# State-space layer, cross-attention and experts on one core: banks for the out products and the variance, keys split earlier, last sums inverted in place

## The chip, the cores and the metric

The kernel runs on one core of a Trainium2 chip (trn2), as one program. The metric is the device time of one execution in microseconds (us). A core has four engines that compute, each with its own queue of instructions: TensorE (PE; its weight loads are shown as PEld) writes its products into eight banks of PSUM, VectorE (DVE), ScalarE (ACT) and GpSimd (POOL, which reads no PSUM). A fifth, SyncE (SP), only issues transfers (DMA). The engines wait for each other through semaphores that the kernel sets by hand.

## The reference

It is one decoder layer in float32 for `x` of 8 x 256 tokens with 512 channels, in three sub-layers, each on a normalised `x` and added to it:

```python
x = x + _L0_attn_ref(_layernorm(x), ...)       # state-space layer, 32 heads of 128
x = x + _L0_xattn_ref(_layernorm(x), ctx_2048, ctx_2048)
x = x + _L0_ffn_ref(_layernorm(x), ...)        # 4 experts
```

In the state-space layer every head has an in-projection for its inner channels and one for its gate, a causal convolution of 4 taps with a silu, decay matrices from cumulative sums, a product `y` with them, and a multiplication by the silu of the gate. The result `h` of four heads (a group) is divided by its root mean square, and an out-projection brings all groups back to 512 channels:

```python
h32 = y * jax.nn.silu(gate.astype(jnp.float32))
g = h32.reshape(b, s, I // gs, gs)
var = jnp.mean(g * g, axis=-1, keepdims=True)
h32 = (g * jax.lax.rsqrt(var + EPS)).reshape(b, s, I)
return norm_w * h32 @ out_proj_w.T
```

The cross-attention takes queries from `x` and both keys and values from `ctx_2048`, with scores between channels (512 x 512 for each of 8 heads of 32 tokens), a softmax, and the product with the values.

## The kernel before, in words

Matmuls with full precision are made of three fp32r products: an operand is split into a high part (a copy that rounds, on ScalarE) and a low part (the operand less its high part, a subtraction, mostly on GpSimd), and high x high, high x low and low x high are summed in PSUM.

The program has the phases `constants`, `state_inputs`, `state_space`, `cross_attention` and `experts`, with a barrier of all engines between them. The change touches two.

`state_space` runs R = 16 rounds `g` (a group of four heads in a half of the tokens) of NS = 8 steps `s`, one step for each head and each 512 tokens. `k = 8 g + s` numbers the steps. Every engine has its own program, written out step by step in a fixed order, and the work of one head runs through several steps like through a pipeline:

- TensorE in step k (line 915 and on): the in-projection of step k into `b_hs[s % 2]`, the turning of step k-1's `xs` into `b_turn`, an out product of the plan `EARLY`, the gate projection of step k-1 into `b_gate`, the `y` product of step k-2 into `b_y` (lines 940 and 942), then the variance where `STATS` has one (steps 2 and 6), then an out product of the plan `TILES`.
- The out product `project` (line 897) multiplies the four heads' `h` of 128 tokens by their out weights, in 12 matmuls into one bank `b_out`. A unit `u` (a round's four heads on 512 tokens) has NT = 4 such tiles. VectorE reads the tile, multiplies it by the inverse root mean square and adds it to `acc` (`add`, line 1102). Tile 0 of a unit's first half is made in step 7, tiles 1 and 2 in step 0, tile 3 in step 1. The other unit's tiles come in steps 2 to 5.
- `statistics` (line 877) sums the squares (`sqsum`) over the channels by four matmuls into the first columns of `b_hs[1]`. VectorE reads them into `vare` (line 1144), and GpSimd raises that to the power -1/2 (line 1060).
- ScalarE in step k: the first tap `cb` (line 995), then `h_hi` and the square of step k-3 (1004, 1008), the decay exponents of step k-1 (983, 1027), `xs`' tanh (1018), the gate's tanh (1023), and last the high parts of the weights that the plan `SPLITS` gives to steps 0, 1, 5, 6 and 7.
- GpSimd in step k: the low parts of these weights (1049), `rstd`, then `h_lo` (1064) and the sum of squares (1072, 1078) of step k-2.
- VectorE in step k: three more taps (1114), `xt` (1125), `xs` (1131), an early `add`, `sg` (1137), `vare`, the skip and the gating of step k-2 (1154, 1159), the mask of the decay matrix (1164), then `add`.
- SP in step k: the decay rows `csl` for step k+2, the `cbt` of a new half, the raw weights of `SPLITS`.

Behind the last round each engine has a tail of a few steps without new heads. There SP loads two tiles of query rows (from the new `x`) and two of key rows (from `ctx`), which are normalised (the queries), split and stored to memory as `query_hi`, `query_lo`, `key_hi` and `key_lo`, so that attention can begin.

`cross_attention` runs 16 steps, one for each 128 tokens. In step k, TensorE makes 16 score tiles for the maxima of step k (line 1453, read by VectorE's maximum, line 1622), and 16 transposed score tiles of steps k-1 and k-2 (line 1466), which ScalarE exponentiates (line 1557), and multiplies these by the values (1479) and by ones (1490) for the sums. The tiles come from `stack_q` and `stack_k`, which are loaded from the split parts in memory (`strips`, line 1309). Queries and keys of step k+2 are loaded, split (`high` on ScalarE, line 1530; `low` on GpSimd, line 1404) and stored in step k. The sums of step k-3 are on 32 partitions' worth of equal rows, so SP stores one row per head to memory (1335), loads them spread over the partitions (1340), VectorE inverts that 128x16 tile (1613), SP stores it (1346) and loads it back as broadcast rows (1353), and GpSimd multiplies the values by them and adds the residual (1421, 1426). A tail of four steps does this for the last tiles.

The order within the queues is all written out by hand, and no planner takes part.

Of the kernel before, what the change touches and what calls it, by code (L numbers as in the profile page):

```python
# [5 lines left out]
F32 = mybir.dt.float32  # L6
# [6 lines left out]
P = 128  # L13
# [633 lines left out]
def state_space(nc, sh):  # L647
# [11 lines left out]
    RING = 4  # L659

# [10 lines left out]
    with ExitStack() as ctx:  # L671
# [12 lines left out]
        xs = sb("xs", [P, 4, CHUNK], F32)  # L684
# [43 lines left out]
        k_rows, k_hi = [csl[:, i, :] for i in range(2)], [csl[:, 2 + i, :] for i in range(2)]  # L728
        q_ld, k_ld = [sem(f"q_rows_loaded{i}") for i in range(2)], [sem(f"k_rows_loaded{i}") for i in range(2)]
        xstat_ok, xvare_ok, xrstd_ok = sem("q_stats_done"), sem("q_variance_ready"), sem("q_rstd_ready")  # L730
        xn_ok, qhi_ok, qlo_ok = sem("q_normalised"), sem("q_hi_ready"), sem("q_lo_ready")
        khi_ok, klo_ok, part_st = sem("k_hi_ready"), sem("k_lo_ready"), sem("parts_stored")
# [22 lines left out]
        def slot_of(kind, t):  # L755
            return nth(kind, t, 0) % RING

# [18 lines left out]
        with nc.Block() as block:  # L776

            @block.sync
            def _(sp):
# [51 lines left out]
                def step(g, s, first=False, last=False, tail=False):  # L831
# [28 lines left out]
                sp.wait_ge(fall_ok, NFALL * NS * R)  # L860
                for i in range(nx):
                    sp.dma_start(k_rows[i], sh.d_ctx[i * P:(i + 1) * P, :]).then_inc(k_ld[i], 16)
                for to, ok, hi, lo in ((sh.d_k, klo_ok, k_hi, k_rows), (sh.d_q, qlo_ok, q_hi, q_rows)):
                    for i in range(nx):
                        sp.wait_ge(ok, i + 1)
                        for part, tile in enumerate((hi[i], lo[i])):
                            sp.dma_start(to[part][i * P:(i + 1) * P, :], tile).then_inc(part_st, 16)
                sp.wait_ge(part_st, 64 * nx)

            @block.tensor  # L870
            def _(pe):
                def statistics(k, u):

                    pe.wait_ge(sum_ok, HPG * (u + 1))
                    pe.wait_ge(conv_ok, 3 * k)
# [5 lines left out]
                def project(g, u, s, i, tail=False):  # L881
# [1176 lines left out]
```

## Time and profile before

| | us |
|---|---|
| median of 3 runs | 2174.16 |
| lowest and highest | 2173.77, 2178.09 |
| the profiled execution | 2172.05 |
| its span | 2170.3 |

| engine | busy us | share of the span |
|---|---|---|
| TensorE matmul | 2029.4 | 94% |
| TensorE weight load | 1545.8 | 71% |
| VectorE | 1465.9 | 68% |
| ScalarE | 1258.8 | 58% |
| GpSimd | 886.8 | 41% |

A profile is of one execution, and its busy times are an average over phases with different limits. A matmul is shown from its start to its modelled end and overlaps the next, so starts tell more than durations. "Idle before" is the time in which the engine had nothing to do ahead of an instruction, with the instruction that released it.

### The profile page before, as it was taken

What the parts mean: (1) busy time and instruction counts of PE and PEld (TensorE: products, weight loads), DVE (VectorE), ACT (ScalarE), POOL (GpSimd) and SP (SyncE); (2) the same over time, 40 slices, a digit from 0 to 9 for tenths busy, and PEclk for the clock granted to TensorE, in tenths of its full rate; (3) what the DMA queues carried; (4) which work ended last, traced back from release to release, by engine and by line L of the source; (5) the groups of instructions that cost most, each with busy time, mean ns of one, the idle gap of its engine ahead of it and who ended that gap; (6) DMA issues with size and microseconds to landing.
All of it is one profiled execution on the core that took longest, in us unless ns stands there. A gap on an engine that the chain in (4) does not pass through costs nothing. (4 is left out here: it accounts for less than half of the span.)

```text
span 2170.3 us, 28737 instructions
## 1 busy us (share of the span) xinstructions
PE 2029.4 (94%) x9864; PEld 1545.8 (71%) x9864; DVE 1465.9 (68%) x2205; ACT 1258.8 (58%) x2499; POOL 886.8 (41%) x691
## 2 busy tenths in 40 slices
PE   5898978999999999999999999999996899995898
PEld 4676867888888888888888888888884333331677
DVE  5787866777766776777776776777674777761653
ACT  3455547566666665665665765765661577774432
POOL 1233333453553543543553543644543123321542
PEclk9999999999999999999999999999998799998899
DMA  4142224131232221235421223221214768853433
GB/s 159 51 151 76 85 96 150 54 83 55 58 101 88 60 77 56 63 127 160 122 73 44 74 81 91 81 66 46 84 44 119 207 188 226 221 158 93 147 94 101
DMA packets 197839, 222.97 MB, mean 103 GB/s; under 512 B 17984, under 2 KB 124608, under 8 KB 197440
## 3 DMA queue, kind: packets, MB, share of 16 engines
q1 hardware_dynamic: 197264, 220.36, 34.5%
q8 instruction: 80, 1.31, 0.3%
q10 hardware_dynamic: 432, 0.79, 0.2%
q14 instruction: 63, 0.52, 0.1%
HBM read 176.53 MB, written 44.56 MB: 102 GB/s over the span
## 5 line engine op out<-in xcount | busy, mean ns | idle before, releaser
L1114 DVE SCALAR_TENSOR_TENSOR s_cb<-b_hs,convp,s_cb 128x510 f32<-128x510 f32 (+2 forms) x384 | 286.8, 747 | 328.0 <-ACT s_cb L995 317.8
L1064 POOL TENSOR_TENSOR s_h_lo<-s_hf,s_h_hi 128x512 fp32r<-128x512 f32 x128 | 170.1, 1329 | 399.0 <-ACT s_h_hi L1004 398.8
L995 ACT ACTIVATE s_cb<-b_hs,convp 128x512 f32<-128x512 f32 x128 | 99.3, 776 | 327.0 <-PE b_hs L173 319.3
L1622 DVE TENSOR_REDUCE x_mx<-x_b_s 128x1 f32<-128x512 f32 x256 | 168.3, 685 | 86.6 <-PE x_b_s L1453 86.2
L983 ACT ACTIVATE s_lm<-s_csl,cs 128x128 f32<-128x128 f32 x512 | 199.8, 390 | 0.0
L1557 ACT ACTIVATE x_pt<-x_b_t 128x512 f32<-128x512 f32 x256 | 148.6, 597 | 75.4 <-PE x_b_t L1466 71.7
L1049 POOL TENSOR_TENSOR s_w_lo<-s_raw,s_w_hi 128x512 fp32r<-128x512 f32 x64 | 98.9, 1565 | 144.5 <-ACT s_w_hi L964 144.5
L897 PE MATMUL s_b_out<-s_o_hi,s_h_hi 128*128 128x512 f32 x504 | 149.5, 419 | 6.8 <-DVE acc L1102 6.8
L940 PE MATMUL s_b_y<-s_lm,s_xt 128*128 128x256 f32 x512 | 152.3, 379 | 0.0
L1453 PEld LDWEIGHTS x_b_s<-x_stack_k,x_stack_q 96*128 96x128 f32 x256 | 51.3, 201 | 136.2 <-DVE x_mx L1622 103.8
L1453 PE MATMUL x_b_s<-x_stack_k,x_stack_q 96*128 96x512 f32 x256 | 123.6, 491 | 24.8 <-DMA x_stack_k<-key_hi 13.8
L1049 POOL TENSOR_TENSOR s_o_lo<-s_raw,s_o_hi 128x512 fp32r<-128x512 f32 x64 | 85.2, 1345 | 132.7 <-ACT s_o_hi L973 132.7
L1164 DVE TENSOR_TENSOR s_lm<-s_lm,s_cbt 128x768 f32<-128x768 f32 x128 | 138.1, 1079 | 0.9 <-ACT s_lm L1027 0.9
L897 PE MATMUL s_b_out<-s_o_lo,s_h_hi 128*128 128x512 f32 x504 | 136.4, 392 | 0.0
L897 PE MATMUL s_b_out<-s_o_hi,s_h_lo 128*128 128x512 f32 x504 | 135.7, 391 | 0.0
L1018 ACT ACTIVATE s_xs<-s_cb 128x512 f32<-128x512 f32 x128 | 80.7, 631 | 82.9 <-DVE s_cb L1114 82.9
L1078 POOL TENSOR_TENSOR s_sqsum<-s_sqsum,s_sq 128x512 f32<-128x512 f32 x96 | 123.5, 1286 | 0.0
L897 PEld LDWEIGHTS s_b_out<-s_o_lo,s_h_hi 128*128 128x128 f32 x504 | 95.1, 189 | 22.1
L1027 ACT ACTIVATE s_lm<-s_lm 128x768 f32<-128x768 f32 x128 | 108.4, 847 | 4.1
L897 PEld LDWEIGHTS s_b_out<-s_o_hi,s_h_lo 128*128 128x128 f32 x504 | 94.6, 188 | 21.8
L1102 DVE SCALAR_TENSOR_TENSOR acc<-s_b_out,s_rstd,acc 128x512 f32<-128x512 f32 x126 | 94.3, 748 | 22.5 <-PE s_b_out L897 22.5
L1137 DVE SCALAR_TENSOR_TENSOR s_sg<-s_sg,s_b_gate 128x512 f32<-128x512 f32 x128 | 87.2, 681 | 32.2 <-ACT s_sg L1023 32.2
(250 smaller groups left out, 5085.1 us busy)
## 6 DMA issues: line engine op xcount, KB each, us to landing
s_csl<-decay_rows SPq DMA_DIRECT2D x128, 256.0 KB, 3.7
s_raw<-in_winT SPq DMA_DIRECT2D x124, 256.0 KB, 4.2
s_raw<-in_woutT SPq DMA_DIRECT2D x64, 256.0 KB, 4.2
cbt_rows<-b_cbt SPq DMA_DIRECT2D x16, 768.0 KB, 4.1
s_cbt<-cbt_rows SPq DMA_DIRECT2D x32, 384.0 KB, 5.1
b_raw<-in_winT SPq DMA_DIRECT2D x36, 256.0 KB, 4.9
x_stack_q<-query_hi SPq DMA_DIRECT2D x32, 256.0 KB, 5.9
m_raw<-in_gu SPq DMA_DIRECT2D x32, 256.0 KB, 3.1
```

The source lines that it names most:

```text
L897: mm = pe.matmul(out_bank(s, tail)[:, :], a[:, q, j, t], b[:, j, :], start=(m == 0 and j == 0), stop=(m == 2 and j == HPG - 1))
L940: pe.matmul(b_y[:, t:t + S], xt[:, s2 % 2, 2 * b, :], lm[:, s2 % 2, b, 0:S], start=(b == 0), stop=False, skip_group_check=True)
L983: act.activation(lm[:, s1 % 2, b, c * P:(c + 1) * P], csl[:, s1 % 4, at:at + P], ACT.Relu, bias=col, scale=-1.0).then_inc(fall_ok, 1)
L1027: act.activation(m, m, ACT.Exp, scale=-1.0).then_inc(exp_ok, 1)
L1049: pool.tensor_tensor(w, src, hi.bitcast(F32), ALU.subtract).then_inc(lo_ok, 1)
L1064: pool.tensor_tensor(h_lo[:, s2 // HPG, s2 % HPG, :], hf[:, s2 % 2, :], h_hi[:, s2 // HPG, s2 % HPG, :].bitcast(F32), ALU.subtract).then_i ...
L1078: pool.tensor_tensor(sqsum[:, :], sqsum[:, :], sq[:, :], ALU.add).then_inc(sum_ok, 1)
L1114: dve.scalar_tensor_tensor(out=o, in0=two(b_hs[s % 2][:, :])[:, :, 0:S - d], scalar=sh.convp[:, bass.ds(j, 1), CTAPS - 1 - d], in1=o, op0= ...
L1164: dve.tensor_tensor(m, m, cbt[:, s1, :], ALU.mult).then_inc(m_ok, 1)
L1453: pe.matmul(b_s[m % 2][:, :], stack[0][0:PK, s, i, j * P:(j + 1) * P], stack[1][0:PK, s, i, :], start=True, stop=True).then_inc(s_ok, 1)
L1557: act.activation(pt[:, i, h, :], bank(m)[:, :], ACT.Exp, scale=SCALE).then_inc(exp_ok, 1)
L1622: dve.tensor_reduce(mx[:, j, i:i + 1], b_s[m % 2][:, :], AX_X, ALU.max).then_inc(max_ok, 1)
```

## The change

In `state_space`:

- `b_out` becomes two banks, and tile i of a unit goes to bank i % 2. A tile waits for the add of the tile two before it. The variance gets a bank `b_var` of its own, so `statistics` waits only for VectorE's reading of the variance before, and the next in-projection no longer waits for `vare`. That fills all eight banks.
- In the tail the last two tiles of the last unit go to `b_gate` and `b_turn`. Before, the second and third did.
- `xs` is a ring of 3 instead of 4.
- The keys of all 16 tiles are split here, in halves of 256 columns: one in step 2 and one in step 4 of each round, through a tile `kpart` with one place for the rows (and low part) and one for the high part. SP loads a half in steps 0 and 3, when the stores of the last one have landed, ScalarE copies it at the end of steps 2 and 4, GpSimd subtracts at the end of its steps 2 and 4, and SP stores both parts in steps 3 and 5. The split of two key tiles behind the last round goes.

In `cross_attention`:

- Loads, split and stores of keys go, and with them the wait of the key strips for the stores.
- The last tile's sums take no way through memory: VectorE inverts the whole 128x512 tile in two halves, and GpSimd scales and adds each half, which SP stores. The tails are one step shorter.

```diff
+    XS = 3
+    KEYS = (2, 4)
...
-        b_gate, b_turn, b_y, b_out = ps("b_gate"), ps("b_turn"), ps("b_y"), ps("b_out")
+        b_gate, b_turn, b_y, b_out = ps("b_gate"), ps("b_turn"), ps("b_y"), [ps("b_out0"), ps("b_out1")]
         b_hs = sh.b_hs
 
-        b_var = b_hs[1][:, 0:NT]
-
-        def out_bank(s, tail):
-
-            return {3: b_gate, 4: b_turn}.get(s, b_out) if tail else b_out
+        b_var = ps("b_var")[:, 0:NT]
+
+        def out_bank(s, i, tail):
+
+            return {4: b_gate, 5: b_turn}[s] if tail and s > 3 else b_out[i % 2]
...
+                    if s - 1 in KEYS:
+                        u, at = key_part(g, s - 1)
+                        sp.wait_ge(klo_ok, u + 1)
+                        for part in range(2):
+                            sp.dma_start(sh.d_k[part][at], kpart[:, 1 - part, :]).then_inc(k_st, 16)
+                    if s in (0, 3):
+                        u, at = key_part(g, KEYS[s // 3])
+                        after(sp, k_st, 32 * u)
+                        sp.dma_start(kpart[:, 0, :], sh.d_ctx[at]).then_inc(k_ld, 16)
...
-                def statistics(k, u):
+                def statistics(u):
 
                     pe.wait_ge(sum_ok, HPG * (u + 1))
-                    pe.wait_ge(conv_ok, 3 * k)
+                    after(pe, vare_ok, u)
...
-                    after(pe, acc_ok, NT * u + i - (min(s - 2, 2) if tail and s > 2 else 0))
-                    if tail and s == 3:
+                    if tail and s == 4:
                         pe.wait_ge(sg_ok, NS * R)
-                    if tail and s == 4:
+                    elif tail and s == 5:
                         pe.wait_ge(xt_ok, NS * R)
+                    else:
+                        after(pe, acc_ok, NT * u + i - 1)
...
-                        if stats(g, s - 1, first) is not None:
-                            pe.wait_ge(vare_ok, stats(g, s - 1, first) + 1)
...
-                        if known(first, s, 4):
-                            act.wait_ge(skip_ok, k - 3)
-                        act.activation(xs[:, s % 4, :], cb[:, :], ACT.Tanh).then_inc(tanh_ok, 1)
+                        if known(first, s, XS):
+                            act.wait_ge(skip_ok, k - XS + 1)
+                        act.activation(xs[:, k % XS, :], cb[:, :], ACT.Tanh).then_inc(tanh_ok, 1)
...
+                        if s in KEYS:
+                            u, _ = key_part(g, s)
+                            act.wait_ge(k_ld, 16 * (u + 1))
+                            act.activation(kpart[:, 1, :].bitcast(F32R), kpart[:, 0, :], ACT.Copy).then_inc(khi_ok, 1)
...
+                    if not tail and s in KEYS:
+                        u, _ = key_part(g, s)
+                        pool.wait_ge(khi_ok, u + 1)
+                        a = kpart[:, 0, :]
+                        pool.tensor_tensor(a.bitcast(F32R), a, kpart[:, 1, :], ALU.subtract).then_inc(klo_ok, 1)
...
                     if more:
-                        low(1, *ahead(g, s, 2))
                         invert(*ahead(g, s, 2))
...
+                p = LAST % 2
+                pool.wait_ge(pv_rd, LAST + 1)
+                pool.wait_ge(o_st[p], 16 * (LAST // 2))
+                for i in range(2):
+                    c = slice(i * E // 2, (i + 1) * E // 2)
+                    pool.wait_ge(recip_ok, LAST + i + 1)
+                    pool.tensor_tensor(o[:, p, c], pv[:, p, c], rsum[:, p, c], ALU.mult).then_inc(scaled_ok, 1)
+                    pool.wait_ge(scaled_ok, LAST + i + 1)
+                    pool.tensor_tensor(o[:, p, c], o[:, p, c], sh.acc[:, LAST - HT, c], ALU.add).then_inc(o_ok, 1)
...
-                        if j == 1 and more:
-                            high(1, *ahead(g, s, 2))
...
-                straight(step, NS, ROUNDS, 3)
+                straight(step, NS, ROUNDS, 2)
+                p = LAST % 2
+                dve.wait_ge(sum_rd, LAST + 1)
+                dve.wait_ge(scaled_ok, LAST - 1)
+                for i in range(2):
+                    c = slice(i * E // 2, (i + 1) * E // 2)
+                    dve.reciprocal(rsum[:, p, c], ssum[:, p, c]).then_inc(recip_ok, 1)
```

## Rows read from the trace of the kernel before

**Rows 1.** Windows of state-space and attention stages: busy by engine, PEclk, DMA share, GB/s.

```profile
324.00:1664.40 1340.40, 1315.43 (x6376) 1098.39 (x6376) 940.36 (x1319) 838.90 (x1759) 635.37 (x481) 0.99 0.27 81
1664.40:1998.40 334.00, 295.90 (x1600) 113.30 (x1600) 207.60 (x412) 213.21 (x380) 84.60 (x75) 0.92 0.67 181
```

**Rows 2.** Waits of TensorE's matmuls: us in total, times, longest.

```profile
PE x_b_s L1453 <- DMA x_stack_k<-key_hi: 13.8, 1, 13.8
...
PE s_b_out L897 <- DVE acc L1102: 6.8, 15, 1.2
...
PE b_hs L173 <- DVE s_vare L1144: 5.6, 16, 0.3
```

**Rows 3.** Timeline of TensorE, steps 6 to 0 of a round, step 2, tail: start, us, instruction.

```profile
1037.84 0.95 PE L877 MATMUL b_hs<-onesf,s_sqsum 128*128 128x1 f32 x8
1039.14 1.16 PE L173 MATMUL b_hs<-x_hi,s_w_hi 128*128 128x512 f32 x4 [0.35 <-DVE s_vare L1144]
...
1041.95 0.60 PE L921 MATMUL s_b_turn<-ident,s_xs 128*128 128x128 f32 x4
1042.30 1.18 PE L173 MATMUL s_b_gate<-x_hi,s_w_hi 128*128 128x512 f32 x4
...
1045.15 0.59 PE L940 MATMUL s_b_y<-s_lm,s_xt 128*128 128x256 f32 x2
...
1051.96 0.60 PE L921 MATMUL s_b_turn<-ident,s_xs 128*128 128x128 f32 x4
1053.08 1.20 PE L897 MATMUL s_b_out<-s_o_hi,s_h_hi 128*128 128x512 f32 x4 [0.53 <-DVE acc L1102]
...
1079.97 0.95 PE L877 MATMUL b_hs<-onesf,s_sqsum 128*128 128x1 f32 x8
1080.79 1.17 PE L897 MATMUL s_b_out<-s_o_hi,s_h_hi 128*128 128x512 f32 x4
...
1631.59 1.20 PE L897 MATMUL s_b_out<-s_o_hi,s_h_hi 128*128 128x512 f32 x4 [1.18 <-DVE acc L1102]
```

**Rows 4.** Timeline of VectorE in the same round.

```profile
1040.34 0.95 DVE L1164 TENSOR_TENSOR s_lm<-s_lm,s_cbt 128x768 f32<-128x768 f32 x1
...
1052.29 0.74 DVE L1102 SCALAR_TENSOR_TENSOR acc<-s_b_out,s_rstd,acc 128x512 f32<-128x512 f32 x1
```

**Rows 5.** Timelines of GpSimd and ScalarE, landing of decay rows (page, part 6), SP's waits.

```profile
1078.29 1.29 POOL L1078 TENSOR_TENSOR s_sqsum<-s_sqsum,s_sq 128x512 f32<-128x512 f32 x1
...
1089.16 1.04 POOL L1072 TENSOR_TENSOR s_sqsum<-s_hf 128x512 f32<-128x512 f32 x1
...
1106.55 0.78 ACT L995 ACTIVATE s_cb<-b_hs,convp 128x512 f32<-128x512 f32 x1 [3.98 <-PE b_hs L173]
...
s_csl<-decay_rows SPq DMA_DIRECT2D x128, 256.0 KB, 3.7
...
SPq L801 <- ACT s_lm L983: 972.6, 124, 10.8
```

**Rows 6.** Weight loads in attention's steps 7 and 14; the key copies: ns min/median/max.

```profile
1811.07 0.19 PEld L1466 LDWEIGHTS x_b_t<-x_stack_q,x_stack_k 128*128 128x128 f32 x1 [0.46 <-issue]
...
1934.37 0.19 PEld L1466 LDWEIGHTS x_b_t<-x_stack_q,x_stack_k 128*128 128x128 f32 x1 [0.43 <-issue]
...
L1530 ACT ACTIVATE x_k_hi<-x_rows_k x14: 630/632/632, 1676.3 to 1908.8; 128x512 fp32r<-128x512 f32 x14
```

**Rows 7.** Timelines of ScalarE and GpSimd at the end of attention.

```profile
1983.46 0.60 ACT L1544 ACTIVATE x_ssum<-x_b_sum 128x512 f32<-128x512 f32 x1 [0.26 <-PE x_b_sum L1490]
...
1984.30 1.26 POOL L1426 TENSOR_TENSOR x_o<-x_o,acc 128x512 f32<-128x512 f32 x1
...
1993.80 1.26 POOL L1426 TENSOR_TENSOR x_o<-x_o,acc 128x512 f32<-128x512 f32 x1
```

**Rows 8.** Groups of attention by form: busy us, mean ns of one, idle before.

```profile
L1613 DVE RECIPROCAL x_rfew<-x_few 128x16 f32<-128x16 f32 x16 | 3.9, 245 | 26.2 <-DMA x_few<-sum_rows 26.2
...
L1594 DVE TENSOR_SCALAR x_vare<-x_mv 128x1 f32<-128x1 f32 x14 | 2.1, 153 | 0.5
```

More of the change, by code:

```diff
@@ L896, in project @@
                         for j in range(HPG):
-                            mm = pe.matmul(out_bank(s, tail)[:, :], a[:, q, j, t], b[:, j, :],
+                            mm = pe.matmul(out_bank(s, i, tail)[:, :], a[:, q, j, t], b[:, j, :],
                                            start=(m == 0 and j == 0), stop=(m == 2 and j == HPG - 1))
@@ L947, in step @@
                     if u is not None:
-                        statistics(NS * R if tail else k, u)
+                        statistics(u)
                     for u, i in tiles(TILES, g, s, first):
@@ L1304, in strips @@
             for w in which:
-                if t >= 2:
-                    eng.wait_ge(part_st[w][s % 2], 2 * landed((g, s - 2), 2))
+                if w == 0 and t >= 2:
+                    eng.wait_ge(part_st[s % 2], 2 * landed((g, s - 2), 2))
                 for c in range(PARTS):
@@ L1317, in load_rows @@
                     at = placed(sp, t * P)
-                    for w in (0, 1) if t < HT else (1,):
+                    if t < HT:
                         if t >= 4:
-                            sp.wait_ge(lo_ok[w], t - 3)
-                        sp.dma_start(rows[w][:, s % 2, :], src[w][bass.ds(at, P), :]).then_inc(rows_ld[w][s % 2], 16)
+                            sp.wait_ge(lo_ok, t - 3)
+                        sp.dma_start(rows[:, s % 2, :], sh.d_x1[bass.ds(at, P), :]).then_inc(rows_ld[s % 2], 16)
                 def store_parts(g, s):
@@ L1357, in step @@
                     k = NS * g + s
-                    old = known(first, s, 3) and not (tail and s >= 3)
-                    if known(first, s, 4) and not (tail and s >= 4):
+                    old = known(first, s, 3) and not (tail and s >= 2)
+                    if known(first, s, 4) and not (tail and s >= 3):
                         load_inverses(back(g, s, 4, NS))
@@ L1381, in step @@
                         store_few(back(g, s, 3, NS))
-                    if known(first, s, 4) and not (tail and s >= 4):
+                    if known(first, s, 4) and not (tail and s >= 3):
                         g4, s4 = back(g, s, 4, NS)
@@ L1432, in step @@
                     if more:
-                        low(1, *ahead(g, s, 2))
                         invert(*ahead(g, s, 2))
-                    if known(first, s, 4) and not (tail and s >= 4):
+                    if known(first, s, 4) and not (tail and s >= 3):
                         scale(g, s, k, first)
                     if more:
-                        low(0, *ahead(g, s, 2))
+                        low(*ahead(g, s, 2))
                 pool.memset(mrow[:, :, :], 0.0).then_inc(mrow_set, 1)
-                straight(step, NS, ROUNDS, 4)
+                straight(step, NS, ROUNDS, 3)
+                p = LAST % 2
[7 more added lines that the diff above has]
+                    pool.tensor_tensor(o[:, p, c], o[:, p, c], sh.acc[:, LAST - HT, c], ALU.add).then_inc(o_ok, 1)
             @block.tensor
@@ L1565, in step @@
                         if j == 11 and more:
-                            high(0, *ahead(g, s, 2))
+                            high(*ahead(g, s, 2))
                         if known(first, s, 2) and not (tail and s >= 2):
@@ L1580, in statistics @@
                     if t < HT:
-                        dve.wait_ge(rows_ld[0][s % 2], landed((g, s - 2), 2))
-                    dve.bn_stats(stats[:, s % 2, :], rows[0][:, s % 2, :] if t < HT else
+                        dve.wait_ge(rows_ld[s % 2], landed((g, s - 2), 2))
+                    dve.bn_stats(stats[:, s % 2, :], rows[:, s % 2, :] if t < HT else
                                  sh.acc[:, t - HT, :]).then_inc(stat_ok, 1)
@@ L1623, in step @@
                                 max_ok, 1)
-                        if known(first, s, 3) and not (tail and s >= 3) and m == 13:
+                        if known(first, s, 3) and not (tail and s >= 2) and m == 13:
                             invert(g, s, first)
```

99 lines of the change are left out of this document (46 added, 53 removed).

## The prediction

> **What bounds the kernel now.** I read the windows by stage first: the state-space stage and the attention stage hold 1674.4 of the 2170.3 us, and in the former TensorE is busy for 1315.4 of 1340.4 us while every other engine is below 71% [rows 1]. Then the list of what TensorE waited for [rows 2], and then the timeline of TensorE through one round [rows 3], because a busy share cannot tell which idle stretch is real. The state-space stage is a stream of matmul groups that lie end to end, with two holes per round. Only what closes those holes, or shortens the two ends of attention where nothing overlaps, can move the time. The profiled execution took 2172.05 us (span 2170.3), which is 2.1 below the median of the three runs, 2174.16. I sum against the span and take the sum off the median.
>
> **Part 1: a bank of its own for the variance.** In step 6 of a round the four variance matmuls write into bank 1 of `b_hs`, so the next step's in-projection must wait until VectorE has read them. From the start of the variance group to the next group it takes 1039.14 - 1037.84 = 1.30 us. In step 2 the same group is followed by an out product without a wait: 1080.79 - 1079.97 = 0.82 [rows 3]. The hole is 0.48 us, and the wait list has it 16 times [rows 2]: 16 x 0.48 = 7.7 us. The new wait, for VectorE's previous read of the variance bank, looks back half a round and never binds.
>
> **Part 2: two banks for the out products.** At step 0 the second out tile of a unit follows the first with little between, and with one bank it waits until VectorE has added the first. From turn to the next group it is 0.35 us where nothing waits (1042.30 - 1041.95) and 1053.08 - 1051.96 = 1.12 here, of which 0.53 is shown as idle; so a hole costs 0.24 more than its idle time [rows 3]. The list has 6.8 us of it, 15 times [rows 2]: 6.8 + 15 x 0.24 = 10.4 us, the last of them in the tail with 1.18 us of idle [rows 3]. VectorE did that add at 1052.29 [rows 4]; with two banks the tile two places later waits for it, which stands behind the gate projection and the y product, so that wait is long over.
>
> What is late next? TensorE arrives 0.5 us earlier at step 7 and 0.8 earlier at step 0. Its tightest input there is the masked decay product, ready at 1040.34 + 0.95 = 1041.29 [rows 4], taken at 1045.15 [rows 3]: 3.9 us of slack. The sum of squares is closer: GpSimd ends it at 1078.29 + 1.29 = 1079.58 [rows 5], TensorE wants it at 1079.97 [rows 3]. But that chain starts at ScalarE behind the in-projection of the same step, so it moves with TensorE. I give back nothing. Ring of three instead of four for `xs`: ScalarE's tanh then waits for VectorE's skip add of three steps before, which stands ahead of the convolution that the tanh waits for anyway: zero.
>
> **Part 3: the keys.** 16 tiles of keys were split in attention (14) and at the end of the state-space stage (2). Now 32 half tiles are split inside the rounds. Each adds one load, one ScalarE copy, one GpSimd subtraction and two stores on SP's queue. A copy of 128x512 takes 0.63 us [rows 6], so a half takes 0.32 to 0.63; a GpSimd operation of 128x512 takes 1.26 [rows 7], so a half takes 0.63 to 1.26, taken at 0.70 since a whole-width operation is mostly its columns. That is 32 x 0.45 = 14 us of ScalarE and 22 us of GpSimd work in 1340 us. ScalarE puts it at the end of steps 2 and 4; before its next operation it sits idle, for 3.98 us behind step 4 [rows 5], so the copy is covered, and would cost its own length if it weren't. The subtraction stands in GpSimd's steps 2 and 4 behind the sum of squares; the next thing on that queue is a subtraction that waits for ScalarE's next step: covered. SP waits 972.6 us for ScalarE in this stage [rows 5]. Queued behind SP's new waits are only the decay rows and weights for two or more steps later.
>
> The tight place is that there is a single buffer for a half: the second load may start only when both stores of the first half have landed. A landing takes 3.7 us [rows 5]. In the round of [rows 5] the sum of squares ahead of the first subtraction ends at 1089.16 + 1.04 = 1090.2, so the subtraction ends at 1090.9, the stores have landed at 1094.6 and the load at 1098.3. ScalarE reaches the copy at 1106.55 - 3.98 = 1102.6 and its next operation at 1106.55: 8.2 us of cover, less the time to issue three transfers. Zero again.
>
> In attention the removed copies free ScalarE and the removed transfers the queues. The key copy early in a step looks like the cause of TensorE's one hole per step, 0.46 us before a weight load. But the last key copy is at 1908.8, and in step 14, which has none, the same hole is there with 0.43 [rows 6]. So the steady part gains nothing. At its start TensorE waits 13.8 us for the first strips [rows 2], and one load of 256 KB of key rows stands among the transfers: at the stage's mean of 181 GB/s [rows 1] it is 1.4 us. The gain is between 0 (it is issued behind the six strips that TensorE needs) and 1.4; I take 0.6, the middle rounded down since the rate is higher where the queues are full. The Trainium skill ("Trainium Kernel Development and Optimization", Key Constraints) says that transfers from all queues run on the same 16 engines and interleave; by that it would be near the 1.4. Later row loads of keys go too, but VectorE's maxima bound those two steps.
>
> **Part 4: the last sums.** Before: ScalarE has the last sums at 1983.46 + 0.60 = 1984.06, then they go to memory, back, are inverted, go to memory, back as broadcast, and GpSimd ends at 1993.80 + 1.26 = 1995.06 [rows 7]. After: two reciprocals of 128x256 on VectorE, then four half operations on GpSimd. GpSimd is busy with the tile before until 1984.30 + 1.26 = 1985.56 [rows 7]. A reciprocal of 128x16 takes 0.245 and a one-column operation 0.153 [rows 8]: (0.245 - 0.153) / 15 = 6 ns a column, so 0.153 + 255 x 0.006 = 1.7 us for a half. From below it can't be under the 0.15 of one column; from above 0.245/16 = 15 ns a column gives 3.9. Reciprocals end at 1985.8 and 1987.5; GpSimd's second half starts there: 1987.6 + 2 x 0.70 = 1989.0. Gain 6.0 us. Ends: 1985.6 + 4 x 0.63 = 1988.1 gives 7.0; reciprocals of 3.9 end at 1991.9 and give 1.8. The store behind it stays. The Trainium skill ("VectorE: DVE Perf Modes", First, the fixed hardware budget) says that the reciprocal is an iterative divide with a repeat count of 8, which speaks against inverting wide rows. Eight cycles a column at VectorE's 0.96 GHz would be 2.1 us for a half by that page, an estimate, and a gain near 5.
>
> **Sum.** 7.7 + 10.4 + 0.6 + 6.0 = 24.7 us. 2170.3 - 24.7 = 2145.6 for the span, 2174.16 - 24.7 = 2149.5 for the median.
>
> **Rivals.**
> (a) *The out product's hole is filled by another wait.* TensorE comes early and stands before something else of VectorE in step 0, the engine that closes step 7 with the add that made the wait [rows 4]. 10.4 back: 2159.9. Against it are the 3.9 us of slack. 8%.
> (b) *ScalarE, freed in attention, closes the hole per step.* 14 steps x 0.46 = 6.4 us more: 2143.1. Step 14 speaks against it. 6%.
> (c) *Slower: the key halves are late.* Place: ScalarE at the end of step 4, behind the chain of stores and load through one buffer; behind ScalarE stand tap, h and decay of step 5, and so TensorE. It costs nothing while the two landings together stay below 2 x 3.7 + 8.2 = 15.6 us, and undoes the whole gain at 15.6 + 24.7/16 = 17.1. With 9 us a landing it is 16 x (18.0 - 15.6) = 38 us against 24.7: 2188. The queues here are at a DMA share of 0.27 [rows 1], which speaks against it. 4%.
> (d) *The change does not take the waits away*, as the holes are put down to the wrong releaser: the starts stay 1.30 and 1.12 us apart and 18.1 us go back, 2167.6. 3%.
> (e) The forecast, with its terms in their bounds: 79%. Its own range is 2144 to 2156: 4.2 for the reciprocal, 0.6 for the strips, and some 3 us either way since TensorE's clock (0.99 and 0.92 granted in the two stages, [rows 1]) falls after idle stretches, of which some get shorter.
>
> **Range and chances.** 2142 to 2160 takes in the forecast, (b) and (a). A measurement of this kernel can tell about 0.2% (4.3 us) from no change. (a), (b) and (e) are faster by more than that, (d) with its spread about once in three: faster 0.94, same 0.02, slower 0.04.
>
> **What would show it.** TensorE's list without the waits for `s_vare` and `acc`; 0.82 us from every variance group to the next; a round shorter by 1.1 us; the attention steps still with their hole; from the last `x_ssum` to the last `x_o` 5 us in place of 11. Wrong would be: a wait of ScalarE for `s_kpart`, new idle time ahead of `s_b_y` or the variance group, reciprocals over 2.5 us.

## The result and the profile after

The changed kernel takes 2146.02 us (median of 4 runs, 2141.58 to 2146.65), the kernel before in the same session 2173.97 (2170.43 to 2178.09). The ratio is 0.9866, with a 95% interval of 0.9844 to 0.9888. The profiled execution took 2141.58 us, with a span of 2139.9. It is the fastest of the four and lies 4.4 below the median, so its trace shows a few us more gain than the kernel has. A second session gave 2144.80 against 2170.29, ratio 0.9882 (0.9866 to 0.9898), which is 25.5 us.

The windows by stage, state space and then attention, with the columns and the counterparts of [rows 1]:

```profile
core 0: us, PE busy (x) PEld busy (x) DVE busy (x) ACT busy (x) POOL busy (x), PEclk, DMA share, GB/s
318.00:1642.80 1324.80, 1310.90 (x6376) 1098.12 (x6376) 948.38 (x1319) 848.75 (x1790) 661.81 (x512) 0.99 0.31 90
1642.80:1968.00 325.20, 294.24 (x1600) 112.45 (x1600) 210.48 (x413) 205.86 (x366) 67.16 (x63) 0.94 0.59 151
```

ScalarE and GpSimd have 31 operations more in the first stage, the DMA share went from 0.27 to 0.31 there and from 0.67 to 0.59 in attention: the keys' work has moved. What TensorE waited for from the start of the first stage to the start of attention (engine, line, releaser: us in total, times, longest):

```profile
PE x_b_s L1478 <- DMA x_stack_k<-key_hi: 13.0, 1, 13.0
PE s_b_turn L933 <- DVE s_xs L1146: 9.9, 1, 9.9
PE s_b_var L890 <- POOL s_sqsum L1091: 3.2, 2, 2.0
...
```

The 16 waits for `s_vare` and the 15 for `acc` of [rows 2] are gone, and no new one took their place. What is left lies at the two ends of the stage. The timeline of TensorE, at the places of [rows 3]:

```profile
1026.14 0.95 PE L890 MATMUL s_b_var<-onesf,s_sqsum 128*128 128x1 f32 x8
1026.95 1.17 PE L173 MATMUL b_hs<-x_hi,s_w_hi 128*128 128x512 f32 x4
...
1039.79 0.60 PE L933 MATMUL s_b_turn<-ident,s_xs 128*128 128x128 f32 x4
1040.14 1.18 PE L911 MATMUL s_b_out<-s_o_hi,s_h_hi 128*128 128x512 f32 x4
...
1067.03 0.95 PE L890 MATMUL s_b_var<-onesf,s_sqsum 128*128 128x1 f32 x8
1067.84 1.17 PE L911 MATMUL s_b_out<-s_o_hi,s_h_hi 128*128 128x512 f32 x4
```

Both variance groups are followed by the next group after 0.81 us (it was 1.30 and 0.82), and the turn by the out product after 0.35 (it was 1.12). The end of attention, ScalarE, VectorE and GpSimd together, counterpart of [rows 7]:

```profile
1959.31 0.60 ACT L1566 ACTIVATE x_ssum<-x_b_sum 128x512 f32<-128x512 f32 x1 [0.26 <-PE x_b_sum L1515]
1959.94 3.37 DVE L1683 RECIPROCAL x_rsum<-x_ssum 128x256 f32<-128x256 f32 x2 [7.38 <-ACT x_ssum L1566]
...
1961.87 0.72 POOL L1464 TENSOR_TENSOR x_o<-x_pv,x_rsum 128x256 f32<-128x256 f32 x1
...
1964.19 0.72 POOL L1466 TENSOR_TENSOR x_o<-x_o,acc 128x256 f32<-128x256 f32 x1
```

From the end of the last sums to the last output it takes 1964.91 - 1959.91 = 5.0 us, in place of 1995.06 - 1984.06 = 11.0.

### The profile page after: what moved, and what is told of

Its sections match the earlier page's. It is cut to its first block and busy times, and to the rows that moved or that the text cites. A ratio compares the mean times of both kernels' runs of the same rounds, so it can differ in the third digit from the quotient of the medians.

```text
span 2139.9 us, 28789 instructions
## 1 busy us (share of the span) xinstructions
PE 2019.6 (94%) x9864; PEld 1541.8 (72%) x9864; DVE 1476.5 (69%) x2206; ACT 1260.6 (59%) x2515; POOL 895.9 (42%) x709
## 3 DMA queue, kind: packets, MB, share of 16 engines
q8 instruction: 80, 1.31, 0.2%
## 5 line engine op out<-in xcount | busy, mean ns | idle before, releaser
L911 PEld LDWEIGHTS s_b_out<-s_o_lo,s_h_hi 128*128 128x128 f32 x504 | 94.9, 188 | 21.9
L1146 DVE SCALAR_TENSOR_TENSOR s_xs<-s_xs,s_cb 128x512 f32<-128x512 f32 x128 | 98.1, 766 | 13.2 <-ACT s_xs L1030 0.7
```

What stands on the lines that cost most here:

```text
L911: mm = pe.matmul(out_bank(s, i, tail)[:, :], a[:, q, j, t], b[:, j, :], start=(m == 0 and j == 0), stop=(m == 2 and j == HPG - 1))
```

## The experiments

Each ratio is to the kernel before in the same session. The experiments lie in three sessions of four kernels each, so a difference between two kernels of different sessions is taken from their ratios. A yardstick helps to read them: TensorE's distance between the variance group of step 6 in round 1 and that of step 6 in round 15 is the length of 14 rounds. The first and last variance rows for the kernel with both bank edits:

```profile
454.56 0.95 PE L877 MATMUL s_b_var<-onesf,s_sqsum 128*128 128x1 f32 x8
...
1599.57 0.95 PE L877 MATMUL s_b_var<-onesf,s_sqsum 128*128 128x1 f32 x8
```

| kernel | ratio to before (95%) | 14 rounds, us |
|---|---|---|
| before | 1 | 1160.99 |
| variance bank alone | 0.9993 (0.9985 to 1.0002) | 1161.20 |
| out banks alone | 0.9954 (0.9942 to 0.9967) | 1151.71 |
| last sums alone | 0.9972 (0.9962 to 0.9982) | 1160.94 |
| keys alone | 1.0005 (0.9997 to 1.0014) | 1161.37 |
| both bank edits | 0.9912 (0.9899 to 0.9925) | 1145.01 |
| all but the keys | 0.9893 (0.9877 to 0.9909) | 1145.02 |
| changed kernel, second session | 0.9882 (0.9866 to 0.9898) | 1145.01 |
| spread row copies | 0.9869 (0.9855 to 0.9883) | 1145.01 |
| ones on GpSimd | 0.9828 (0.9813 to 0.9844) | 1145.01 |
| key half late, within the cover | 0.9930 (0.9913 to 0.9947) | 1152.28 |
| key half late, beyond it | 1.0021 (1.0011 to 1.0030) | 1171.44 |
| both attention edits | 0.9819 (0.9804 to 0.9833) | 1145.01 |

**The variance bank alone.**

```diff
-        b_var = b_hs[1][:, 0:NT]
+        b_var = ps("b_var")[:, 0:NT]
...
-                    pe.wait_ge(conv_ok, 3 * k)
+                    after(pe, vare_ok, u)
...
-                        if stats(g, s - 1, first) is not None:
-                            pe.wait_ge(vare_ok, stats(g, s - 1, first) + 1)
```

> The kernel before with one edit: the variance of a unit goes into a PSUM bank of its own. My theory: the 16 waits for the variance at step 7 go, each is worth 0.48 us, so 7.7 us in all. The variance group of step 6 then lies 0.82 us from the next group, as that of step 2 does, and the waits for the old out sums stay at 15. Rival, the hole is put down to the wrong releaser: the distance stays 1.30 us and the time doesn't move. Rival, the gained time is lost again at step 0, where VectorE's add is then waited for longer: the sum of waits for the out sums grows by up to 7.7 us and the time stays.

It gives nothing: 0.9993, with 1 inside the interval, and 14 rounds of unchanged length. Of the two rivals, the one that moves the hole holds. Its TensorE timeline in the same round, and its list of waits:

```profile
1039.57 0.95 PE L877 MATMUL s_b_var<-onesf,s_sqsum 128*128 128x1 f32 x8
1040.38 1.17 PE L173 MATMUL b_hs<-x_hi,s_w_hi 128*128 128x512 f32 x4
...
1053.22 0.60 PE L919 MATMUL s_b_turn<-ident,s_xs 128*128 128x128 f32 x4
1054.83 1.20 PE L897 MATMUL s_b_out<-s_o_hi,s_h_hi 128*128 128x512 f32 x4 [1.00 <-DVE acc L1100]
```

```profile
PE s_b_out L897 <- DVE acc L1100: 15.5, 16, 2.4
```

The first hole closed as expected (0.81 us), and the second, one step later, grew from 0.53 to 1.00 us: the sum of these waits went from 6.8 to 15.5. The reason was in the trace of before all along, on ScalarE:

```profile
1041.55 0.63 ACT L973 ACTIVATE s_o_hi<-s_raw 128x512 fp32r<-128x512 f32 x1
1042.08 1.14 ACT L964 ACTIVATE first_w_hi<-s_raw 128x512 fp32r<-128x512 f32 x2
1043.12 0.76 ACT L995 ACTIVATE s_cb<-b_hs,convp 128x512 f32<-128x512 f32 x1
```

ScalarE takes the first tap of step 7 at 1043.12 with no idle time ahead of it, although the in-projection that it reads ended at about 1042 [rows 3]. It comes straight from its weight splits. So VectorE's chain of step 7, at whose end stands the add of 1052.29 [rows 4], starts when ScalarE is free and not when TensorE is. TensorE earlier at step 7 only waits longer for that add. The variance bank alone shows the same chain at the same distance. Its add is

```profile
1054.03 0.74 DVE L1100 SCALAR_TENSOR_TENSOR acc<-s_b_out,s_rstd,acc 128x512 f32<-128x512 f32 x1
```

which is 1054.03 - 1039.57 = 14.46 us behind the start of the variance group, against 1052.29 - 1037.84 = 14.45 in the kernel before, while TensorE's own work between the two became 0.49 us shorter.

**The out banks alone.**

```diff
-        b_gate, b_turn, b_y, b_out = ps("b_gate"), ps("b_turn"), ps("b_y"), ps("b_out")
+        b_gate, b_turn, b_y, b_out = ps("b_gate"), ps("b_turn"), ps("b_y"), [ps("b_out0"), ps("b_out1")]
...
-                    after(pe, acc_ok, NT * u + i - (min(s - 2, 2) if tail and s > 2 else 0))
...
+                    else:
+                        after(pe, acc_ok, NT * u + i - 1)
```

> The kernel before with one edit: two PSUM banks that the out products use by turns. My theory: 15 waits for VectorE's add go, with 6.8 us shown as idle and 0.24 us more for each, so 10.4 us in all. Tile 0 of a unit and the next group at step 0 then follow each other without idle time, and the variance waits stay at 16. Rival, another wait of VectorE fills the hole: the time stays, and TensorE's list has a new wait in step 0. Rival, only the time shown as idle comes back: 6.8 us.

0.9954 is 10.0 us, against 10.4. The waits for `acc` are gone, and the one for the variance is as it was:

```profile
PE b_hs L173 <- DVE s_vare L1145: 5.5, 16, 0.3
```

Fourteen rounds are 9.28 us shorter, 0.66 each, and from the last of them to the last variance group of the tail it takes 27.70 us in place of 29.13. This excludes the rival by which only the 6.8 us of idle time come back.

**Both bank edits.** The two diffs above in one kernel.

> The kernel before with both bank edits and nothing else. The two alone gave about 1.5 and 10 us by the ratios, though the trace of the changed kernel has 18 us in this stage. Theory: the edits are not a sum. TensorE's wait in step 0 ends at VectorE's add, the end of a chain that ScalarE starts in step 7 whatever TensorE does, so the variance bank alone only moves 0.48 us per round from one hole into the other. With both edits TensorE keeps both: 18.1 us (16 x 0.48 + 10.4), a round shorter by 1.1. Rival, the gains are a plain sum of the single ones: 11.5 us, and the missing rest comes from another part of the change.

0.9912 is 19.1 us (16.3 to 21.9), and 14 rounds are 15.98 us shorter, 1.14 each, against -0.2 and 9.3 for the single edits. The sum of the single ones is excluded: the variance bank is worth nothing without the out banks, and 6.7 us in these 14 rounds behind them.

**The last sums alone.**

```diff
-                straight(step, NS, ROUNDS, 3)
+                straight(step, NS, ROUNDS, 2)
...
+                for i in range(2):
+                    c = slice(i * E // 2, (i + 1) * E // 2)
+                    dve.reciprocal(rsum[:, p, c], ssum[:, p, c]).then_inc(recip_ok, 1)
...
+                    pool.tensor_tensor(o[:, p, c], pv[:, p, c], rsum[:, p, c], ALU.mult).then_inc(scaled_ok, 1)
+                    pool.wait_ge(scaled_ok, LAST + i + 1)
+                    pool.tensor_tensor(o[:, p, c], o[:, p, c], sh.acc[:, LAST - HT, c], ALU.add).then_inc(o_ok, 1)
```

> The kernel before with one edit: the sums of attention's last tile are inverted where they lie, in two halves of 128x256 on VectorE, and scaled in four half operations on GpSimd, in place of the way through memory. My theory: from the end of the last sums on ScalarE to the last output tile it takes 5 us in place of 11, a gain of 6.0 us; the trace of the changed kernel had 6.4. Rival: the transfers of the last tiles were hidden behind the experts' first loads anyway, and the gain is under 2 us.

0.9972 is 6.1 us (3.9 to 8.2). The two bank edits' 19.1 us and these 6.1 make 25.2 of the changed kernel's 25.5. In this trace it is 1986.58 + 0.72 - 1982.30 = 5.0 us from the last sums to the last output. TensorE's first turning of the experts stage comes 41.2 us behind its last turning in attention, where the kernel before has 47.6, so the 6 us reach the next stage:

```profile
1981.70 0.60 ACT L1558 ACTIVATE x_ssum<-x_b_sum 128x512 f32<-128x512 f32 x1 [0.26 <-PE x_b_sum L1504]
1982.33 3.37 DVE L1677 RECIPROCAL x_rsum<-x_ssum 128x256 f32<-128x256 f32 x2 [7.41 <-ACT x_ssum L1558]
...
1986.58 0.72 POOL L1455 TENSOR_TENSOR x_o<-x_o,acc 128x256 f32<-128x256 f32 x1
```

**The keys alone, and all but the keys.** The first has from the change only `kpart`, the ring of three for `xs`, and what goes with them in both stages:

```diff
+                        if s in KEYS:
+                            u, _ = key_part(g, s)
+                            act.wait_ge(k_ld, 16 * (u + 1))
+                            act.activation(kpart[:, 1, :].bitcast(F32R), kpart[:, 0, :], ACT.Copy).then_inc(khi_ok, 1)
...
-                        if j == 1 and more:
-                            high(1, *ahead(g, s, 2))
```

> The kernel before with the keys' part alone: 32 half tiles of keys split in steps 2 and 4 of a round, through one buffer, and a ring of three for xs; banks and last sums as before. My theory: nothing in the state-space stage, and 0.6 us at attention's start (0.9 in the trace of the changed kernel), so 0 to 1.4 in all. Rival, the freed ScalarE closes attention's hole per step: 6.4 us faster, and the distance between turned maxima falls by 0.4 us. Rival, the halves are late: slower, with waits of ScalarE for the raw half tile and new idle time of TensorE in steps 4 and 5. Rival, the clock: less idle time in attention gives higher granted clock and a few us there.

> The changed kernel with the keys' part undone: both bank edits and the last sums. Theory: the keys' part is worth 0 to 1.4 us, so this kernel gains 24.1 us on the one before and lies within 1.5 us of the changed kernel run beside it. Rival, the moved keys give several us that the single run could not show, through the shorter queue in attention: 3 to 5 us slower than the changed kernel.

Keys alone: 1.0005, so between 0.7 us faster and 3.0 slower. All but the keys: 2146.22 against 2144.80 for the changed kernel beside it, 1.4 us slower, with intervals that overlap. With both bank edits the 14 rounds agree to 0.01 us with and without the keys. With the old banks the keys alone made them 0.38 us longer, all of it in one round, where the wait for `acc` at 970.0 is 0.78 us in place of 0.40. At attention's start, the one place where I had put a gain, the time from the last variance group to the first scores is 27.5, 27.1, 26.9, 28.4, 25.2 and 25.4 us in the six kernels with the old order of keys and 25.3 to 28.3 in the eight traces with the new one. A gain of 0.6 us can't be seen in that. The rival of ScalarE closing attention's hole is excluded: nine steps of attention's steady part take between 158.5 and 158.8 us in all three kernels and in the one before. So is that of late halves: in the kernel with the keys alone, as in the changed one, no engine waited for a half.

**The changed kernel again.**

> The changed kernel as it is, for comparison on the same chip. The sum of its parts is 24.7 us. The first result was 28 us, of which its trace had 3.4 us ahead of the state-space stage, in code that the change does not touch. Theory: those 3.4 us are spread between executions and not the change's, so this run gains 24 to 26 us. Rival: they are the change's, and it gains 28 again, with the first variance group some 3 us earlier.

25.5 us by the medians. But its first turning of the state-space stage is at 324.2, some 3 us earlier than the 327.3 of before, just as in the first trace. In the other eleven variants it falls between 321.8 and 327.1, and four of the five built on the changed kernel, with the same code ahead of it, have it at 326.0 to 327.1. So it is a spread between executions, though by the hour of the first variance group in this one run (370.60 against 373.45 before) the rival would have held.

**Rows of the maxima spread over attention's step.** The changed kernel, and on ScalarE

```diff
-                        if 3 <= j < 3 + HH and known(first, s, 1) and not (tail and s >= 1):
-                            h = j - 3
+                        if j in (3, 5, 7, 9) and known(first, s, 1) and not (tail and s >= 1):
+                            h = (j - 3) // 2
```

> The changed kernel with one edit in attention: the four copies of turned maxima on ScalarE lie behind exponentials 3, 5, 7 and 9 of a step in place of 3 to 6. Theory: these four copies in a row, and not the key copy that the change removed, make TensorE wait once per step, 0.43 us ahead of a weight load in a step of 17.6 us, so that the distance between turned maxima falls by 0.3 us and the time by 4 us. Rival, the hole stands behind VectorE's maxima: nothing changes. Rival, TensorE now waits for the later rows: slower by up to 14 x 0.5 = 7 us.

2141.91 against 2144.80: 2.9 us faster (4 were expected), with intervals that overlap. The trace decides it. Nine steps take 156.66 us in place of 158.70, 0.23 each. ScalarE's timeline in the second trace of the changed kernel, where four copies lie between exponentials, and what TensorE's weight load pays for it once per step:

```profile
1821.94 0.60 ACT L1579 ACTIVATE x_pt<-x_b_t 128x512 f32<-128x512 f32 x1
1822.56 0.59 ACT L1583 ACTIVATE x_stack_q<-x_b_turn 32x512 fp32r<-32x512 bf16 x1
1823.17 0.60 ACT L1579 ACTIVATE x_pt<-x_b_t 128x512 f32<-128x512 f32 x1
1823.79 0.59 ACT L1583 ACTIVATE x_stack_q<-x_b_turn 32x512 fp32r<-32x512 bf16 x1
1824.40 1.85 ACT L1579 ACTIVATE x_pt<-x_b_t 128x512 f32<-128x512 f32 x3
```

```profile
1842.75 0.19 PEld L1491 LDWEIGHTS x_b_t<-x_stack_q,x_stack_k 128*128 128x128 f32 x1 [0.45 <-issue]
```

With the copies spread, ScalarE waits for TensorE between them, so it is not behind there, and in attention's steady part no weight load of `x_b_t` has that hole any more:

```profile
1822.18 1.08 ACT L1579 ACTIVATE x_pt<-x_b_t 128x512 f32<-128x512 f32 x2 [0.52 <-PE x_b_t L1491]
1823.29 0.59 ACT L1583 ACTIVATE x_stack_q<-x_b_turn 32x512 fp32r<-32x512 bf16 x1
1824.26 1.08 ACT L1579 ACTIVATE x_pt<-x_b_t 128x512 f32<-128x512 f32 x2 [0.39 <-PE x_b_t L1491]
```

So these copies in a row were its cause, and not the key copy. It is worth about half of what it shows as idle.

**The key halves late, in two doses.** The changed kernel with a wait ahead of the second load of a round. The first dose:

```diff
                         after(sp, k_st, 32 * u)
+                        if s == 3:
+                            sp.wait_ge(exp_ok, NS * g + 4)
                         sp.dma_start(kpart[:, 0, :], sh.d_ctx[at]).then_inc(k_ld, 16)
```

> The changed kernel, with the second load of a key half in each round made late on purpose: it waits until ScalarE has ended the decay exponential of step 4, which stands right before the copy of that half. In the changed kernel the load is issued 9 us ahead of the copy. Theory: a landing takes 1.8 us, so the copy is some 2.2 us late and ends ahead of the end of the in-projection, since ScalarE sits idle for 3.67 us there: no change in the time, and ScalarE's wait for the raw half appears 16 times. Rival (c) in its weaker form, TensorE feels any delay of the copy: 16 x 2.2 = 35 us slower.

and the second has, in its place,

```diff
+                            sp.wait_ge(hs_ok, NS * g + 6 - PRE_HS)
```

> The changed kernel, with the second load of a key half in each round made later still: it waits for the end of the in-projection of step 5, which is what ScalarE's next operation waits for. Theory: the cover is gone, the copy ends 2.4 us behind the point where ScalarE would go on. Of that, 1.31 us are taken up by ScalarE's next idle stretch, behind the decay of step 5, and the rest, 1.1 us per round, reaches the sum of squares and the variance group of step 6: 16 x 1.1 = 18 us slower, at most 16 x 2.4 = 38. Rival, the slack of the later steps takes it all: within 3 us of the changed kernel.

In the first dose ScalarE waits in all 16 rounds, 2.3 us each, and in 15 of them TensorE takes no notice: the rounds are as long as before to 0.01 us. ScalarE's list of waits, and its timeline in round 9, where 1.38 of the 3.67 us of cover are left:

```profile
ACT s_kpart L1048 <- DMA s_kpart<-in_ctx: 36.4, 16, 3.0
```

```profile
1102.22 0.42 ACT L1048 ACTIVATE s_kpart<-s_kpart 128x256 fp32r<-128x256 f32 x1 [2.19 <-DMA s_kpart<-in_ctx]
1104.02 0.78 ACT L1009 ACTIVATE s_cb<-b_hs,convp 128x512 f32<-128x512 f32 x1 [1.38 <-PE b_hs L173]
```

Yet it is 10.4 us slower than the changed kernel by the ratios, where nothing was expected, and 7.26 of them fall into one step of round 8. That is where the tokens change halves, and SP also stores and loads 1 MB of `acc` and four tiles of `cbt`. SP's queue and then ScalarE's there:

```profile
1011.12 0.33 SPq L865 DMA_DIRECT2D s_kpart<-in_ctx  x1
1011.50 0.43 SPq L826 DMA_DIRECT2D x_rows<-acc  x1
...
1018.39 2.42 SPq L799 DMA_DIRECT2D s_raw<-in_woutT  x2
```

```profile
1020.21 0.85 ACT L1041 ACTIVATE s_lm<-s_lm 128x768 f32<-128x768 f32 x1
1027.11 0.72 ACT L984 ACTIVATE s_raw<-s_raw,normw 128x512 f32<-128x512 f32 x1 [6.05 <-DMA s_raw<-in_woutT]
```

The out weights (`in_woutT`) stand behind the waiting load in SP's queue. In the changed kernel, whose rounds lie 3.1 us earlier in its trace, they are issued 10.3 us earlier, so 7.2 us of delay are the wait's, and they have landed before ScalarE comes to them at 1019.16:

```profile
999.29 0.33 SPq L863 DMA_DIRECT2D s_kpart<-in_ctx  x1
...
1008.07 1.18 SPq L799 DMA_DIRECT2D s_raw<-in_woutT  x2
```

The other 3 of the 10.4 us lie outside the 14 rounds, in stretches that differ by as much from execution to execution, and no run here tells their cause.

In the second dose the cover is gone. ScalarE's timeline in round 9, without a gap between copy and tap, and TensorE's list:

```profile
1119.25 0.42 ACT L1048 ACTIVATE s_kpart<-s_kpart 128x256 fp32r<-128x256 f32 x1 [6.16 <-DMA s_kpart<-in_ctx]
1119.57 0.76 ACT L1009 ACTIVATE s_cb<-b_hs,convp 128x512 f32<-128x512 f32 x1
```

```profile
PE s_b_var L892 <- POOL s_sqsum L1093: 21.6, 17, 7.9
```

TensorE now waits for the sum of squares in step 6 of every round, as expected, where the changed kernel has two such waits (3.2 us) in all. It is 30.2 us slower than the changed kernel by the ratios (18 were expected). The step that grows does so by 0.64 to 1.20 us in twelve rounds, by 2.9 to 3.3 in three, and by 11.2 in round 8. The three are the first, third and fifth round. In the third, the wait itself is 1.5 us and the step 3.3 longer. The granted clock over 15 us is 0.83, 0.89 and 0.89 there (372 to 387, 535 to 550 and 705 to 720 us), a mean over stretches at its lower level, 1.2 GHz, and at its upper, 2.4. Behind the shorter waits of the fourth, sixth and seventh round it is 1.00. So the usual price is some 0.8 us per round, somewhat below the 1.1 that was forecast. The twelve usual rounds make about 10 us, the three at the lower clock 9.3 and round 8 makes 11.2, together near the 30.

**The rows of ones on GpSimd.** The changed kernel, and

```diff
                 pool.memset(mrow[:, :, :], 0.0).then_inc(mrow_set, 1)
+                pool.wait_ge(mrow_set, 1)
+                for i in range(NS):
+                    after(pool, ones_set, i)
+                    pool.memset(stack[1][PK:, i, :, :].bitcast(F32), 1.0).then_inc(ones_set, 1)
+                pool.wait_ge(ones_set, NS)
...
-                        if first:
-                            dve.memset(stack[1][PK:, s, :, :].bitcast(F32), 1.0).then_inc(ones_set, 1)
```

> The changed kernel with one edit in attention: the rows of ones that complete the key stacks are set by GpSimd ahead of its first step, in place of VectorE at the end of steps 0 to 3. Theory: VectorE's memset takes 1.77 us and TensorE waits 1.7 to 3.3 us for the first maximum of the next step because of it, so TensorE's wait for the maxima falls by 5 to 7 us and the time with it. Rival, the wait is put down to VectorE but the part rows behind the maxima set it: nothing changes. Rival, GpSimd is late with the ones: a new wait of TensorE in step 1.

2134.83 us, 11.7 faster than the changed kernel by the ratios (10.0 by the medians of two sessions), and 9.7 in the trace over the first four steps. Expected were 5 to 7, the waits alone. TensorE's wait for the maxima in its list falls from 10.9 us to

```profile
PE x_b_s L1483 <- DVE x_mx L1647: 3.5, 11, 0.9
```

a fall of 7.4. The other 2.3 is in no list of waits. It would fit the 0.5 us of idle time ahead of each memset on VectorE, here in the second run of the changed kernel:

```profile
1705.94 1.76 DVE L1674 MEMSET x_stack_k<- 32x2048 f32 x1 [0.48 <-issue]
1707.74 1.98 DVE L1642 TENSOR_REDUCE x_mx<-x_b_s 128x1 f32<-128x512 f32 x3
```

1.76 + 0.48 is 2.24 us, and the four steps are 1.8 to 3.1 us shorter, 2.4 in the mean. That this idle time is the missing part is argued and not shown. GpSimd does the same memset in 1.80 us, in time in which TensorE waits for its first strips anyway.

**Both attention edits.**

> The changed kernel with both edits in attention: ScalarE's four copies of turned maxima spread over exponentials 3, 5, 7 and 9, which alone gave 0.22 us per step in the trace, and the rows of ones set by GpSimd. Theory: they touch different holes of TensorE and add up: 3.5 + 6 = some 9 us faster than the changed kernel, some 34 us faster than the one before. Rival: the shorter idle time lowers the granted clock in attention and takes part of it back.

2132.34 us, 0.9819 of the kernel before: 39.3 us faster than that, where 34 were expected, and by the ratios 13.7 faster than the changed kernel, against 2.8 and 11.7 for the two alone. It is the fastest kernel of this study. The edits add up within the noise, and the clock took nothing back: 1.00 is granted over 156 us of attention's steady part here as in the changed kernel.

## Why the prediction was right, and where its working was not

The forecast of 24.7 us stands against 28.0 (first session) and 25.5 (second), and the forecast time of 2149.5 against 2146.02. By the trace of the changed kernel the lead over the one before is 3.3 us at the first variance group, ahead of the first hole that the change closes, 18.4 more by the last, 0.9 at attention's start, 1.6 in attention's steps and 6.4 at its end. The first and the fourth are the spread of single executions: the first four distances between turned maxima sum to 73.2 us there and to 75.4 in the second trace of the same kernel.

**Parts 1 and 2 together** were forecast at 18.1 us and are 18.4 in the trace and 19.1 by the ratio. The addition of 0.24 us per hole to the idle time was needed: the out banks alone gave 10.0.

**Part 1 by itself was wrong.** "The hole is 0.48 us, and the wait list has it 16 times: 7.7 us" is not a term of its own. It is 0 without part 2. The step that failed is that I looked for the next late thing only on the inputs of TensorE's matmuls in steps 7 and 0, after both edits, and never asked what sets the hour of the add that the second hole ends at. [rows 4] show the add's place on VectorE but not where its chain begins, and that is ScalarE's busy stretch of step 6. The sum came out because the change has both edits, and that was luck as far as the term of Part 1 goes. Rival (a), that the second hole be filled by another wait, did not come about: nothing new was late in the changed kernel, as the slack of 3.9 us had said.

**Part 3** was right in the rounds (zero) and not shown at attention's start: 0.6 us is below the spread of 3 us of that stretch, and the single run says 0.7 faster to 3.0 slower. The bound of 1.4, by which the Trainium skill's rule of interleaving transfers ("Trainium Kernel Development and Optimization", Key Constraints) was to decide, can't be read from these runs. What the traces do show is that loads issued behind large transfers landed later: in the changed kernel 256 KB of weights took 8.7 and 8.9 us to land where 2 MB had been issued just ahead (938 us) and 7.2 behind `acc` and `cbt` in round 8, with a median of 4.4 for these weights. All of these stand on SP's queue, so whether transfers of different queues interleave is not shown.

The cover was larger than I made it. The prediction took 3.7 us for each landing, from the decay rows. The stores of the halves took 1.7 and 1.8 in the median and the loads 2.9. Among the loads, the sixteen second ones, whose cover it is, took 2.0 to 2.4:

```profile
L863 SPq DMA_DIRECT2D s_kpart<-in_ctx x32: 332/418/699, 323.8 to 1570.9; - x32
L1046 ACT ACTIVATE s_kpart<-s_kpart x32: 398/402/405, 343.1 to 1580.3; 128x256 fp32r<-128x256 f32 x32
...
s_kpart<-in_ctx SPq DMA_DIRECT2D x32, 128.0 KB, 2.9
```

In round 9 the load is issued at 1080.18, the copy that needs it starts at 1089.54, and ScalarE is idle for 3.67 us behind that. **Rival (c)** had the right mechanism, a copy late beyond ScalarE's cover, and the right start of its price: nothing within it. But it charged TensorE with every us beyond, and in the second dose it pays some 0.8 of the 2.4 us: ScalarE's next idle stretch, 1.31 us ahead of 1100.95 in the changed kernel, is gone there. And it missed the place where lateness costs first. "Queued behind SP's new waits are only the decay rows and weights for two or more steps later" holds for the change as it is, but in round 8 these weights are late first, and cost 7.3 us while ScalarE's cover in every other round was still whole.

**Rival (b)** was excluded, as step 14 had said: the steady part gained nothing, because the hole belongs to another copy, which the spread rows show. **Rival (d)** is excluded by the lists.

**Part 4** was forecast at 6.0. It gave 6.1 alone by the ratio, 6.0 in the traces up to the last output, and 6.4 up to the experts' first turning. VectorE's two reciprocals took 3.37 us, 1.69 each, against 1.7 from the slope of [rows 8]. The Trainium skill ("VectorE: DVE Perf Modes", First, the fixed hardware budget) gives the reciprocal a repeat count of 8. From that 2.1 us was the estimate; the measurement is a fifth below it, and it decides. GpSimd's halves took 0.72 against 0.70.

## What to carry to other kernels

A hole that ends at another engine's operation is worth its length only if that operation would also come earlier; before adding two holes in one loop, follow the releaser of the later one back to the engine that sets its hour. If it is an engine that runs without a gap, the first hole's gain moves into the second, and two edits that give 0 and 10 us alone can give 19 together, as here. And a wait put into a transfer queue also holds back what is queued behind it. Here that cost 7.3 us in the one round with the most behind it, while the instruction that the wait was reckoned for still cost nothing.

## What the runs showed of the hardware

- A memset of 32x2048 took 1.76 us on VectorE with 0.48 us of idle time ahead of it, and 1.80 on GpSimd. Taking it from VectorE gave 2.4 us each in the mean of four steps, though TensorE's listed waits fell by 1.85 each.
- A reciprocal of 128x256 took 1.69 us on VectorE, which is 6.6 ns a column, and one of 128x16 took 0.245.
- With both bank edits, where TensorE has no hole in a round, 14 rounds repeat to 0.01 us from execution to execution and from kernel to kernel (1145.01 us in five kernels). With the holes they repeat to 0.05 (1160.99 and 1160.94). The stretches with idle time around them vary by 3 to 5 us (321.8 to 327.3 for the first turning, 25.2 to 28.4 up to the first scores). An edit of 1 us is seen in the former and not in the latter.
